# Probability matmuls of an attention step issued between the second and the third maximum matmul

## The edit

In every step the call of `pv` moves up by one score pair and two slots. Before, a step was: score pair 0, two slots, score pair 1, two slots, `pv`, and in two of the steps a fifth slot. After: score pair 0, two slots, `pv`, score pair 1, two slots, and in the same two steps the fifth slot. Which waits stand ahead of each matmul, and what the other engines do, is unchanged.

```diff
                 for s in range(16):
                     score(g, par, s, 0, first)
                     slots(2)
-                    score(g, par, s, 1, first)
-                    slots(2)
                     if s > 0:
                         pv(g, par, s - 1, first)
                     elif not first:
                         pv(g - 1, 1 - par, 15)
+                    score(g, par, s, 1, first)
+                    slots(2)
                     if s % 8 == 3:
                         slots(1)
```

## What the kernel has to compute

```python
scores = jnp.einsum('bhqd,bhkd->bhqk', q, k) / np.sqrt(HEAD_DIM)
attn = jax.nn.softmax(scores, axis=-1)
out = jnp.einsum('bhqk,bhkd->bhqd', attn, v)
```

## Baseline

| what | before |
|---|---|
| time, median of 3 | 791.22 us |
| profiled execution: its span | 790.9 us |
| TensorE matmuls busy | 717.2 us (91%) |
| VectorE busy | 533.5 us (67%) |
| ScalarE busy | 348.7 us (44%) |
| row maxima, L809, 512 reductions | 320.0 us, 684 ns each |
| exponentials, L614, 256 activations | 249.3 us, 1021 ns each |
| granted TensorE clock in the attention stretch, 190 to 530 us | 1.00 |

### Profiler output for the unedited kernel

One profiled execution on the slowest core, in us unless ns is written; L12 is line 12 of the kernel. 1 busy time (PEld: TensorE's weight loads), 2 busy tenths in 40 slices (PEclk: granted clock), 3 DMA queues, 4 the chain that ended last, 5 costly groups with the idle time before them and its releaser, 6 DMA issues.

```text
span 790.9 us, 11149 instructions
## 1 busy us (share of the span) xinstructions
PE 717.2 (91%) x3168; PEld 292.9 (37%) x3169; DVE 533.5 (67%) x1070; ACT 348.7 (44%) x440; POOL 119.8 (15%) x118
## 2 busy tenths in 40 slices
PE   3897677999999999999999999996799999999993
PEld 2442143222222222222222222132475456766641
DVE  4486898888888888888888888038723044444335
ACT  1511001666666766666766666821430023333311
POOL 4001402200100101001010010016404300000055
PEclk9999798999999999999999999999659999999997
DMA  8648112711210512105122250134202325444255
GB/s 321 254 78 162 40 31 51 253 41 50 68 36 23 206 48 68 34 27 201 47 72 65 99 207 28 36 119 174 108 1 100 138 80 147 140 152 153 100 159 187
DMA packets 42427, 85.08 MB, mean 108 GB/s; under 512 B 9312, under 2 KB 19424, under 8 KB 40736
## 3 DMA queue, kind: packets, MB, share of 16 engines
q1 hardware_dynamic: 31744, 49.59, 20.6%
q0 software_dynamic: 6192, 27.00, 9.6%
q10 hardware_dynamic: 4464, 8.13, 2.8%
HBM read 53.71 MB, written 30.80 MB: 107 GB/s over the span
## 4 chain that ended last, share of the span: by engine, by line
PE 69%; DVE 16%; issue 5%; DMA 4%; POOL 2%; ACT 2%; SPq 1%; DVEq 0%; POOLq 0%; ACTq 0%
PE ps L1062 20%; PE ps L1226 14%; PE ps L1189 14%; PE ps L1211 13%; DVE mxh L809 6%; PE ps L1390 3%; PE ps L1364 2%; POOL wgu_sb L531 2%; DMA q_parts_d<-wgu_sb 1%; PE ps L1384 1%; DVE tmp L906 1%; DVE r L723 1%; DVE r L771 1%; ACT rx L614 1%; DVE tmp L722 1%
## 5 line engine op out<-in xcount | busy, mean ns | idle before, releaser
L809 DVE TENSOR_REDUCE mxh<-ps 128x1 f32<-128x512 f32 x512 | 320.0, 684 | 48.8 <-PE ps L1189 44.0
L614 ACT ACTIVATE rx<-ps 128x1024 f32<-128x1024 f32 x256 | 249.3, 1021 | 121.5 <-PE ps L1211 120.6
L1189 PE MATMUL ps<-r 96*128 (+1 forms) x512 | 171.2, 387 | 20.9 <-DVE mxh L809 20.2
L1211 PE MATMUL ps<-r 99*128 99x512 bf16 x512 | 153.9, 383 | 2.4 <-issue 1.7
L1226 PE MATMUL ps<-rx,r 128*32 128x512 f32 x1024 | 136.4, 605 | 0.7 <-ACT rx L614 0.7
L1189 PEld LDWEIGHTS ps<-r 96*128 96x128 bf16 x512 | 49.6, 97 | 136.7 <-DVE mxh L809 90.0
L1062 PE MATMUL ps<-r,sgu_sb 128*128 128x512 f32 x208 | 96.9, 626 | 2.0 <-ACT r L641 2.0
L1211 PEld LDWEIGHTS ps<-r 99*128 (+1 forms) x512 | 38.9, 97 | 128.2 <-ACT rx L614 59.0
L475 POOL TENSOR_TENSOR r<-r (+1 forms) x16 | 20.2, 1265 | 355.2 <-DMA r<-inv_d 355.2
L1005 DVE TENSOR_SCALAR r<-ps,mcol 128x128 f32<-128x128 f32 x124 | 42.3, 404 | 33.1 <-PE ps L1364 33.1
L1062 PEld LDWEIGHTS ps<-r,sgu_sb 128*128 128x128 f32 x208 | 41.5, 202 | 52.9 <-issue 49.9
(11 more groups left out here) (169 smaller groups left out, 512.7 us busy)
## 6 DMA issues: line engine op xcount, KB each, us to landing
r<-rows_d SPq DMA_DIRECT2D x31, 256.0 KB, 2.7
moe_d<-r ACTq DMA_DIRECT2D x31, 256.0 KB, 2.1
rows_d<-c_bc POOLq DMA_DIRECT2D x3, 2560.0 KB, 11.3
wgu_sb<-in_wmod SPq DMA_DIRECT2D x1, 4096.0 KB, 23.9
o_d<-r SPq DMA_DIRECT2D x16, 256.0 KB, 2.2
r<-in_wd SPq DMA_DIRECT2D x1, 4096.0 KB, 12.9
q_parts_d<-wgu_sb SPq DMA_DIRECT2D x16, 192.0 KB, 2.8
r<-q_parts_d SPq DMA_DIRECT2D x16, 192.0 KB, 3.5
```

The lines of the kernel that those rows point to most:

```text
L614: nc.scalar.activation(probs[:, (2 * s + i) % 4, :], ps[:, 2 * i:2 * i + 2, :].rearrange("p b n -> p (b n)"), ACT.Exp, scale=DH ** -0.5).t ...
L809: V.reduce_max(mxh[:, half, u:u + 1], bank, AX).then_inc(max_read, 1)
L1189: T.matmul(bank, q_ring[0:KROWS, par, half, hd, (t % 4) * P:(t % 4 + 1) * P], keys(g, 0, KROWS, kh * HALF, HALF), start=True, stop=True).t ...
L1211: last = T.matmul(ps[:, 2 * i + j, :], keys(g, 0, AROWS, kt * P, P), q_ring[0:AROWS, par, half, 2 * i + j, :], start=True, stop=True)
```

## A guess before measuring

The prediction took a ring of TensorE and VectorE, 2.92 us a step, as the bound, unchanged by the move. To 791 us it added 6 (copy), 6 (transposition) and 7 (last group): about 810 us, range 800 to 818.

## Timing with the edit

The edit cost 2.6% of the run time.

The changed kernel takes 811.63 us (median of 4 runs, 809.62 to 813.74) against 791.08 us of the kernel before (4 runs). The ratio is 1.026 with a 95% interval of 1.0239 to 1.0281, so the change costs 19 to 22 us. The profiled execution has a span of 808.9 us, 18.0 more than that of before.

A forecast was written before the change was run, and what follows sets the result against it.

The forecast's parts named there:

- the ordinary step would stay at 2.92 us: Attention steps without extra work: no work is added or removed and the order is cyclically alike, so 2.92 us stays.
- the new loop: Score pair 1, its exponential, then the probability matmuls: some 2.8 us, just hidden below the 2.92 us of a step.
- The last group, forecast at 7 us: Last group, without slots: steps of 2.13 us become 2.8, 0.7 more in some eleven steps, 7 us.
- The loop term: Last group: score pair 1, exponential and probability matmuls take 2.8 us a step and bind there.
- The copy of the output bank, forecast at 6 us: At each half, the 0.60 us copy of bank 4 delays the probability matmuls: some 0.4 us, 15 times, 6 us.
- The transposition of the maxima, forecast at 6 us: It follows its last maximum matmul without the probability matmuls (1.06 us) between: 0.4 us lost, 15 times, 6 us.
- The sum, 810 us: Whole kernel: 791 + 6 + 6 + 7, about 810 us; slower by over 0.3% had chance 0.88.
- The way to the other side: Fourth slot's bank wait, some 0.18 us a step, vanishes over some 110 steps: about 771 us; faster by over 0.3%: 0.06.

## Looking back

### Why the prediction was right, and where a step was off

The main cause of the measured outcome: moving the probability matmuls up does nothing for an ordinary attention step and takes the slack away in three kinds of exceptional places. Attention, 8 groups of 16 steps, became 22.4 us longer. Of this 10.1 us lie where a half of the row maxima ends (8.5 in the first seven groups, 1.6 in the last): a maximum matmul more than usual, then a transposition of the maxima. Another 7.5 us lie in the last group, where there are no more maximum matmuls to fill in, and 4.8 us in the steps behind a copy of the output bank. With all of these put right and the new order kept everywhere else, the kernel took 788.6 us, not 811.6, and 0.9961 (0.9934 to 0.9989) of the time before.

**That the ordinary step would stay at 2.92 us: right.** A ring of TensorE and VectorE sets it: four reductions of 2.48 us, and 0.44 us in which VectorE waits for the first maximum matmul behind the probability matmuls. Read in a circle the new order is the old one with the score pairs swapped. 63 ordinary steps took 184.37 us before and 184.37 after.

**That the new loop, from the second pair of score matmuls of a step to its exponential to the probability matmuls, would just hide: right, at 2.72 us in place of the 2.8 forecast.** In the last group, where nothing else holds, it shows by itself: 2.72 us a turn. The start of the exponential came 0.64 us behind its scores, not 0.72.

**The last group, forecast at 7 us: right.** Its last eleven steps grew from 23.02 to 30.47 us, by 7.45; with the old order put back in these steps alone they took 23.02 again. The loop term was a little large (2.72, not 2.8), the step before was 2.09 on average (23.02 by eleven), not 2.13, and 0.6 of the 7.45 belong to the copy of the output bank that stands in one of the eleven.

**The copy of the output bank, forecast at 6 us: right in kind, a little large.** The matmuls of the next half waited behind a copy of 0.59 us that had become part of their loop. It cost 4.84 us outside the last eleven steps. With the copy put between the two exponentials 4.61 of these went away, and 0.59 in the last eleven.

**The transposition of the maxima, forecast at 6 us as the whole loss at the end of a half of the maxima: this step was off.** The prediction said that the transposition now follows its last maximum matmul without the probability matmuls between, "0.4 us, 15 times". That happens: TensorE's wait in front of the transpositions grew from 1.9 to 13.6 us (from 190 us on), and fell to 2.1 when the old order was put back in the step ahead of them. But these places cost 10.1 us, not 6: in the first seven groups 4.1 in the distances with the transposition, and 4.4 in those with the extra maximum matmul, which the prediction left out. Two steps in each group have a fifth maximum matmul. It used to stand directly behind the probability matmuls, where it filled VectorE's 0.44 us of idle time; behind the second score pair it fills nothing. With it put back there alone, that step went from 3.52 to 3.15 us, as before, and the first seven groups gained 5.35 us, while the wait in front of the transposition stayed at 13.6. The term was too small because only one of its two parts was seen.

**The sum, 810 us against 811.6: nearer than its terms, by luck.** The terms came to 19 us, and attention lost 22.4. The profiled execution gave 1.4 back at the start of attention and 3.0 behind it, so that its span grew by 18.0; the medians differ by 20.5.

**The way to the other side, that the fourth slot's wait for its bank vanishes: did not happen.** Its condition, that no later slot (maximum matmul) takes over the wait, failed. In an ordinary step the weight load of the last slot ahead of the probability matmuls waits 0.41 us for VectorE in the kernel before and in the changed one alike. The slots kept their order and their three banks; that last slot was the fourth of the step and is now the second of the next.

Behind these places stands that TensorE's matmuls start in the order of the program: when the probability matmuls wait for ScalarE, the score pair behind them waits as well. The Trainium skill states this order for matmuls ("TensorE: Matmul & The Clock Gate", section "Step-by-step: what each phase is for"). The trace agrees: in a step in which the probability matmuls waited for the copy of the output bank, the score pair behind them needed only an exponential that had ended at 292.44 us, and yet it started at 293.98, 1.00 us behind the start of the held-up matmuls.

### What to carry to other kernels

In a loop that repeats, a move within the body may be only a rotation: write the order as a circle, and if the circle is the same, look for the gain or loss in the steps that break it (ends of halves, the last group without filler, extra work in some steps), where a few tenths of a microsecond of slack decide. Moving a consumer up shortens nothing unless what it feeds was late, and it shortens the time that its own input has; count for each exceptional step what now stands between that input and it. Small work that fits into another engine's idle time (here one maximum matmul directly behind the probability matmuls, and a copy between two exponentials) has to move along with that idle time.

### What was not expected of the hardware

The stretch behind attention holds the same work in all kernels, but in the profiled executions it took from 269.8 to 273.6 us (from the start of the last probability matmuls to the end), at a mean granted clock of 0.94 in the three shorter and 0.93 in the four longer. Between the kernel before and the changed one the difference of 3.0 us arises in the 40 us from some 21 us behind attention on, in which TensorE is busy for only 29 us: the granted clock was 0.76 there before and 0.84 in the changed kernel. Sixteen matmuls of 512 columns (L1062) in it make 2.9 us of the difference: they held TensorE for 9.90 us at a granted clock of 0.70 before, and for 6.97 us at 1.00 in the changed kernel. Likewise the first steps of attention ran at the lower level in some executions (0.50 from 140 to 143 us in two of them) and had left it sooner in others (0.85 in the changed kernel); the first distance of probability matmuls was 3.57 or 3.58 us there and 2.93 here. Such differences of 1 to 4 us stand beside every total in this study, and that is why the sums of distances were used to tell where the time went.
